# Routing layer 0's tokens unit by unit inside the mixing stage, with a fixed place per expert

**Profile.** The page is one execution under the profiler, slowest core; times in us unless marked ns, Lnnn a source line. Parts: engine busy times, 40 slices in busy tenths (PEclk is TensorE's granted clock), DMA queues, the critical chain, the costliest instruction groups (busy, mean ns, idle before and its releaser), DMA issues. The chain is left out here.

```text
span 1269.8 us, 27743 instructions
## 1 busy us (share of the span) xinstructions
PE 986.5 (78%) x8908; PEld 649.7 (51%) x8908; DVE 819.6 (65%) x1770; ACT 691.0 (54%) x1325; POOL 583.2 (46%) x793
## 2 busy tenths in 40 slices
PE   3789653999857988888882655199999599999987
PEld 1456431777753544444431333188888345555553
DVE  1565241767648999999943776133333699999992
ACT  1356343868614777677762454022222277777775
POOL 3467537011012565565551466411110367777775
PEclk9899776999995999999985676599999699999999
DMA  4321042578652222222201344456665112211111
GB/s 135 107 55 47 26 130 69 163 201 237 194 169 81 77 72 70 68 75 66 70 22 33 112 120 119 143 160 194 184 192 163 41 45 54 55 53 51 51 45 30
DMA packets 151735, 126.30 MB, mean 99 GB/s; under 512 B 23760, under 2 KB 134272, under 8 KB 151648
## 3 DMA queue, kind: packets, MB, share of 16 engines
q1 hardware_dynamic: 141904, 107.05, 29.6%
q0 software_dynamic: 8016, 17.71, 4.9%
q10 hardware_dynamic: 1728, 0.46, 0.2%
HBM read 77.83 MB, written 44.70 MB: 96 GB/s over the span
## 5 line engine op out<-in xcount | busy, mean ns | idle before, releaser
L2089 ACT ACTIVATE attend_probs<-attend_attend_ps 128x512 f32<-128x512 f32 x640 | 351.1, 600 | 161.9 <-PE attend_attend_ps L2163 154.5
L2163 PE MATMUL attend_attend_ps<-attend_q,attend_ks 50*128 50x512 f16 (+3 forms) x1024 | 236.9, 308 | 19.4 <-ACT attend_probs L2089 17.3
L2052 POOL TENSOR_SCALAR_AFFINE_SELECT attend_probs<-attend_probs 128x512 f32<-128x512 f32 x256 | 158.8, 638 | 159.4 <-ACT attend_probs L2089 158.5
L2131 PE MATMUL attend_attend_ps<-attend_ks,attend_q 48*128 48x512 f16 (+3 forms) x1024 | 191.2, 317 | 25.7 <-DMA attend_ks<-k_stack 16.4
L2176 PE MATMUL attend_attend_ps<-attend_probs,attend_vals 128*32 128x512 f32 (+3 forms) x2048 | 181.2, 451 | 0.0
L2258 DVE TENSOR_REDUCE attend_neg_max<-attend_attend_ps 128x2 f32<-128x1024 f32 x128 | 155.0, 1211 | 10.1 <-PE attend_attend_ps L2143 10.0
L2143 PE MATMUL attend_attend_ps<-identb,stairs 64*128 64x128 bf16 (+1 forms) x1280 | 144.2, 213 | 0.0
L2163 PEld LDWEIGHTS attend_attend_ps<-attend_q,attend_ks 50*128 50x128 f16 x1024 | 71.0, 94 | 116.0 <-ACT attend_probs L2089 93.1
L2260 DVE TENSOR_REDUCE attend_neg_max<-attend_attend_ps 128x2 f32<-128x768 f32 x128 | 121.8, 952 | 8.9 <-PE attend_attend_ps L2143 8.1
L2143 PEld LDWEIGHTS attend_attend_ps<-identb,stairs 64*128 64x128 bf16 x1280 | 105.8, 100 | 17.5 <-issue 4.7
L1800 DVE TENSOR_TENSOR experts_hidden<-experts_experts_ps,experts_gate 128x512 f32<-128x512 f32 x39 | 27.0, 692 | 136.0 <-ACT experts_gate L1779 136.0
(11 more groups left out here) (319 smaller groups left out, 1954.9 us busy)
## 6 DMA issues: line engine op xcount, KB each, us to landing
experts_w_in<-in_L_ffn_w_dram SPq DMA_DIRECT2D x78, 176.0 KB, 2.4
q_stack<-middle_parts SPq DMA_DIRECT2D x24, 256.0 KB, 3.5
k_stack<-middle_parts SPq DMA_DIRECT2D x24, 256.0 KB, 3.8
attend_q<-q_stack SPq DMA_DIRECT2D x64, 96.0 KB, 2.1
attend_ks<-k_stack SPq DMA_DIRECT2D x64, 96.0 KB, 2.2
middle_w_in<-in_L_ffn_W_dram SPq DMA_DIRECT2D x23, 256.0 KB, 2.6
middle_w_out<-in_L_ffn_W_dram SPq DMA_DIRECT2D x23, 256.0 KB, 3.3
experts_rows<-sorted POOLq DMA_DIRECT2D x39, 128.0 KB, 2.5
```

The source lines that it names most:

```text
L2052: pool.affine_select(out=block_, in_=block_, compare_op=ALU.is_ge, fill=0.0, base=0, pattern=[[0, GH], [1, P]], channel_multiplier=-1).the ...
L2089: act.activation(probs[:, u.par, 2 * c + side, :], ps[:, PROB + side, :], ACT.Exp, scale=SCALE ** -2)\
L2131: pe.matmul(ps[:, bank + side, col:col + (qt + 1) * P], q[rows(side, KR), g, pair, qt * P:(qt + 1) * P], ks[rows(side, KR), g, pair, 0:(qt ...
L2163: mm = pe.matmul(ps[:, PROB + side, col:col + S - kt * P], ks[rows(side, KM), g, pair, kt * P:(kt + 1) * P], q[rows(side, KM), g, pair, kt ...
```

**Starting point.**

| | us |
|---|---|
| median of three runs (1270.44 to 1271.68) | 1271.04 |
| the profiled execution, its own time | 1271.35 |
| its span in the trace | 1269.8 |
| PE busy (share of the span) | 986.5 (78%) |
| DVE busy | 819.6 (65%) |
| ACT busy | 691.0 (54%) |
| POOL busy | 583.2 (46%) |
| mix0 | about 14 to 162 |
| middle0 | about 163 to 378 |
| experts1 begins | about 814 |

**Task.**

```python
x = x + _L0_attn_ref(xn, ...) + _L0_ffn_ref(xn, ...)

# inside _L0_ffn_ref; D = 128, DF = 512, E = 8
y = _layer_norm(x + _mha(x, Wqkv, bqkv, Wo, bo), g1, be1)
z = _layer_norm(y + _moe(y, Wg, W1, b1, W2, b2), g2, be2)

def _moe(x, Wg, W1, b1, W2, b2):
    logits = xf @ Wg.T
    idx = jnp.argmax(logits, axis=-1)
    for e in range(E):
        m = (idx == e)[:, None].astype(xf.dtype)
        h = jax.nn.relu(xf @ W1[e] + b1[e])
        out = out + m * (h @ W2[e] + b2[e])
```

**Patch.** Layer 0 takes over layer 1's layout, and both layers share one sorted buffer of 144 tiles (18.9 MB). The whole buffer is cleared once, by nine DMAs that ScalarE issues in setup; the clearing of 31 tiles (4.1 MB) in mix0 and of the tails in middle1 goes. In mix0 a unit is routed and ranked right behind its logits, and POOL scatters unit t - 7 at the end of step t; units 6 and 7 are left to middle0. The mixing writes y straight to its final buffer. In middle0 DVE makes tables of each tile's expert and first row, POOL loads the tiles' rows by them, and tile n belongs to step 4 + n.

```diff
+FILLS = 9
+FILL = (E * PLACE // ROWS + SPARE) // FILLS
...
# setup, scalar engine
+            act.wait_ge(k.zero_set.sem, 1)
+            for n in range(FILLS):
+                first, m = n * FILL, FILL
+                act.dma_start(k.sorted[first * ROWS:(first + m) * ROWS, :].rearrange("(a p r) d -> p a (r d)", a=m, p=P),
+                              k.zeros[:, :].unsqueeze(1).broadcast_to([P, m, ROWS * D // P])).then_inc(k.zero_out.sem, 16)
             for n in range(4):
                 act.wait_ge(turned.sem, min(4 * n + 4, 14))
...
# mix0, sync engine
-                if 1 <= t.n < 4:
-                    sp.wait_ge(zero_set.sem, 1)
-                    for f in fills[t.n - 1::3]:
-                        fill(*f)
...
-                if active(t, 5, UNITS):
-                    keep(t - 5)
...
# mix0, gpsimd, at the end of a step
+                if active(t, 7, UNITS):
+                    pool.wait_ge(y_ready.sem, y_ready.done(t - 7))
+                    scatter_unit(pool, k, (t - 7).n)
...
# mix0, tensor engine, in logits(u)
+                if u.past(1):
+                    route_ranks(pe, k, u.n - 1, ps[:, PT, QT * E:2 * QT * E])
...
# mix0, vector engine
+                if active(t, 6, UNITS):
+                    route_choice(dve, then, k, (t - 6).n)
...
+                    if u.past(1):
+                        then(route_row_of(dve, k, u.n - 1, ps[:, PT, QT * E:2 * QT * E]))
                     dve.tensor_copy(k.logits[:, u.n * QT:(u.n + 1) * QT, :],
                                     ps[:, PT, 0:QT * E].rearrange("p (j e) -> p j e", j=QT)).then_inc(logits_done.sem, 1)
+                    if u.past(1):
+                        route_rows(dve, then, k, u.n - 1)
...
+def route_choice(dve, then, k, n):
+    logits, hot, ties = k.logits[:, n * QT:(n + 1) * QT, :], k.hot[:, n * QT:(n + 1) * QT, :], k.ties[:, :, :]
+    then(dve.tensor_reduce(k.best[:, :], logits, X_AXIS, ALU.max))
+    then(dve.tensor_tensor(ties, logits, k.best[:, :].unsqueeze(2).broadcast_to([P, QT, E]), ALU.is_equal))
+    then(dve.tensor_tensor(ties, ties, k.weight[:, :].unsqueeze(1).broadcast_to([P, QT, E]), ALU.mult))
+    then(dve.tensor_reduce(k.best[:, :], ties, X_AXIS, ALU.max))
+    then(dve.tensor_tensor(hot, ties, k.best[:, :].unsqueeze(2).broadcast_to([P, QT, E]), ALU.is_equal))
+    for j in range(QT):
+        following = k.ahead[:, n % 2, j + 1, :] if j < QT - 1 else k.ahead[:, (n + 1) % 2, 0, :]
+        ins = dve.tensor_tensor(following, k.ahead[:, n % 2, j, :], hot[:, j, :], ALU.add)
+        if j < QT - 1:
+            then(ins)
+    ins.then_inc(k.hot_done.sem, 1)
...
+def route_ranks(pe, k, n, rank):
+    pe.wait_ge(k.hot_done.sem, k.hot_done.done(n))
+    pe.matmul(rank, k.before[:, :], k.hot[:, n * QT:(n + 1) * QT, :].rearrange("p j e -> p (j e)"), start=True, stop=False)
+    return pe.matmul(rank, k.ones[:, :], k.ahead[:, n % 2, :, :].rearrange("p j e -> p (j e)"), start=False, stop=True)
...
+def scatter_unit(pool, k, n):
+    pool.wait_ge(k.rows_ready.sem, k.rows_ready.done(n))
+    if n == 0:
+        pool.wait_ge(k.zero_out.sem, 16 * FILLS)
+    for t in range(n * QT, (n + 1) * QT):
         done = k.scattered[0][t % 4]
         if t >= 4:
             pool.wait_ge(done.sem, t // 4 * 16)
-        pool.indirect_dma_start(k.sorted0, bass.IndirectOffsetOnAxis(ap=k.rank_row[:, t:t + 1], axis=0), k.y[:, t, :], None)\
+        pool.indirect_dma_start(k.sorted, bass.IndirectOffsetOnAxis(ap=k.rank_row[:, t:t + 1], axis=0), k.y[:, t, :], None)\
             .then_inc(done.sem, 16)
...
# middle1, sync engine
-            for e in range(E):
-                row = sp.value_load(k.tail_row[0:1, e:e + 1], min_val=e * PLACE, max_val=e * PLACE + T)
-                sp.dma_start(k.sorted1[bass.ds(row, ROWS), :].rearrange("(a p) d -> p a d", p=P), zeros[:, :, :])\
-                  .then_inc(tail_out.sem, 16)
-            sp.wait_ge(tail_out.sem, tail_out.done(0))
...
# middle0
-    FIRST_TILE = 3 * PARTS_OF_STEP
+    FIRST_TILE = PARTS_OF_STEP + 1
...
# middle0, gpsimd
-            pool.wait_ge(routing.rows_ready.sem, 1)
-            scatter(pool, k)
+            scatter_unit(pool, k, LAST - 1)
+            scatter_unit(pool, k, LAST)
+            pool.wait_ge(tables_ready.sem, 1)
             for done in k.scattered[0]:
                 pool.wait_ge(done.sem, NT // 4 * 16)
+            for n in range(RING):
+                load_rows(n)
+            for t, part, n in order:
+                if n >= 1 and tile(n + 3):
+                    load_rows(n + 3)
+                if part == 2 and row(t - 2):
+                    sine_products(t - 2)
...
# middle0, tensor engine
             def turn_rows(n):
-                pe.wait_ge(loaded[n % RING].sem, (n // RING + 1) * (LOADS * 16))
+                pe.wait_ge(rows_in[n % RING].sem, (n // RING + 1) * 16)
...
# middle0, vector engine
-            route_choice(dve, k, routing, ps[:, HID0, :], ps[:, HID0 + 1, :])
+            route_choice(dve, then, k, LAST)
+            dve.wait_ge(ranked.sem, 1)
+            then(route_row_of(dve, k, LAST, ps[:, HID0, 0:QT * E]))
+            route_rows(dve, then, k, LAST)
+            tile_tables(dve, then, k, table, 0, ps[:, HID0 + 1, 0:E], tables_ready)
```

More of the change, by code:

```diff
@@ L533, in gain_and_bias @@
                 pool.wait_ge(res_g_done.sem, res_g_done.done(u))
[L534 to L537, removed]
+                pool.tensor_tensor(k.y[:, u.n * QT:(u.n + 1) * QT, :], res_g[:, :, :], wide(k.row[:, R_BE1, :]), ALU.add)\
                     .then_inc(y_ready.sem, 1)
@@ L756, in _ @@
         def _(dve):
+            then = in_turn(dve, route_step)
             dve.tensor_scalar(same[:, :], k.batch_mask[:, :], 0.0, None, ALU.is_equal).then_inc(same_set.sem, 1)
@@ L803, in normalise @@
                 dve.tensor_tensor(rows, rows, sums[:, :].unsqueeze(2).broadcast_to([P, QT * MH, B]), ALU.mult).then_inc(normed.sem, 1)
+            route_start(dve, then, k)
             for t in steps:
@@ new lines, in _, with in_turn, then, route_start @@
+            dve.wait_ge(logits_done.sem, logits_done.done(UNITS - 1))
+def in_turn(eng, step):
+    steps = [0]
+    def then(instruction):
+        steps[0] += 1
+        instruction.then_inc(step.sem, 1)
+        eng.wait_ge(step.sem, steps[0])
+    return then
+def route_start(dve, then, k):
+    then(dve.tensor_scalar(k.weight[:, :], k.counted[:, 0:E], -1.0, float(E), ALU.mult, ALU.add))
+    then(dve.tensor_scalar(k.ahead[:, 0, 0, :], k.counted[:, 0:E], k.ident[:, 0:1], float(PLACE), ALU.mult, ALU.mult))
@@ L853, in scatter, with route_rows @@
+def route_rows(dve, then, k, n):
+    here = slice(n * QT, (n + 1) * QT)
+    then(dve.tensor_reduce(k.row_f[:, here], k.row_of[:, :, :], X_AXIS, ALU.add))
+    dve.tensor_copy(k.rank_row[:, here], k.row_f[:, here]).then_inc(k.rows_ready.sem, 1)
+def scatter_unit(pool, k, n):
[3 more added lines that the diff above has]
+    for t in range(n * QT, (n + 1) * QT):
         done = k.scattered[0][t % 4]
@@ L855, in scatter, with table_buffers @@
             pool.wait_ge(done.sem, t // 4 * 16)
-        pool.indirect_dma_start(k.sorted0, bass.IndirectOffsetOnAxis(ap=k.rank_row[:, t:t + 1], axis=0), k.y[:, t, :], None)\
+        pool.indirect_dma_start(k.sorted, bass.IndirectOffsetOnAxis(ap=k.rank_row[:, t:t + 1], axis=0), k.y[:, t, :], None)\
             .then_inc(done.sem, 16)
+def table_buffers(sb, layer):
+    b = Kept()
+    TL = TILES[layer]
+    b.total, b.filled = sb("total", [P, E]), sb("filled", [P, E, T // ROWS])
+    b.tiles, b.tiles_to, b.moved = sb("tiles", [P, E]), sb("tiles_to", [P, E]), sb("moved", [P, E])
+    b.passed, b.expert_f, b.start_f = sb("passed", [P, TL, E]), sb("expert_f", [P, TL]), sb("start_f", [P, TL])
+    return b
@@ new lines, in tile_tables @@
+def tile_tables(dve, then, k, b, layer, counted_ps, ready):
+    TL, MOST = TILES[layer], T // ROWS
+    then(dve.scalar_tensor_tensor(out=b.total[:, :], in0=k.counted[:, 0:E], scalar=-float(PLACE), in1=counted_ps,
+                                  op0=ALU.mult, op1=ALU.add))
+    then(dve.scalar_tensor_tensor(out=b.filled[:, :, :], in0=k.counted[:, 0:MOST].unsqueeze(1).broadcast_to([P, E, MOST]),
+                                  scalar=float(ROWS), in1=b.total[:, :].unsqueeze(2).broadcast_to([P, E, MOST]),
+                                  op0=ALU.mult, op1=ALU.is_lt))
+    then(dve.tensor_reduce(b.tiles[:, :], b.filled[:, :, :], X_AXIS, ALU.add))
+    then(dve.tensor_tensor_scan(b.tiles_to[:, :], k.ones[:, 0:E], b.tiles[:, :], 0.0, ALU.mult, ALU.add))
+    last = b.tiles_to[:, :].unsqueeze(1).broadcast_to([P, TL, E])
+    then(dve.tensor_tensor(b.passed[:, :, :], last, k.counted[:, 0:TL].unsqueeze(2).broadcast_to([P, TL, E]), ALU.is_le))
+    then(dve.tensor_reduce(b.expert_f[:, :], b.passed[:, :, :], X_AXIS, ALU.add))
+    then(dve.tensor_tensor(b.passed[:, :, :], b.passed[:, :, :], last, ALU.mult))
+    then(dve.tensor_reduce(b.start_f[:, :], b.passed[:, :, :], X_AXIS, ALU.max))
```

(98 more changed lines are left out.)

88 lines of the change are left out of this document (12 added, 76 removed).

**Estimate beforehand.** The prediction took PE to bound the second stage from its first tile on. It summed 1271 - 28 + 8 + 6 - 6 = 1251 us, 8 times in 10 between 1235 and 1266 us.

**After the run.** The edit cost 2.8% of the run time.

The kernel got slower: 1307.06 us (median of 8 runs, 1302.29 to 1307.62) against 1271.12 us before (median of 8 runs). The ratio is 1.0276, with a 95% interval of 1.0264 to 1.0288. The span of the profiled execution is 1305.5 us against 1269.8 us, 35.7 us more.

| stretch, from mark to mark | before, us | after, us | difference |
|---|---|---|---|
| start to the mixing's first load of x | 14.8 | 58.2 | +43.4 |
| mixing, to the second stage's first load | 147.7 | 165.5 | +17.8 |
| second stage, to the first attention's first matmul | 220.7 | 188.3 | -32.4 |
| first attention, to layer 1's first load of z | 298.4 | 305.9 | +7.5 |
| to the second experts' first PE work | 136.8 | 135.8 | -1.0 |

The account below looks back on a forecast made before the run.

Parts of the forecast that it names:

- The start: At the kernel's start: clearing 18.9 MB fills the queues for 55 us or more, first loads of x late, 6 us lost.
- The mixing: In the mixing: six units' scatters on POOL in its last steps and small dependent DVE operations, 8 us lost.
- The second stage: In the second stage: 8 scatters left instead of 32, tiles from step 4, end near 348 instead of 376 us, 28 us gained.
- a tail of 14 us: At the second stage's end: the last row's products, split and store hang behind the tile steps, some 14 us.
- the early start of the tiles: In the second stage: tiles begin at step 4, the first at about 182 us on the old time axis.
- The clearing of the tails ahead of the second experts: Ahead of the second experts: without 9 us of tail-clearing issues they start some 6 us earlier.
- The way named as the strongest to the other side: In the first five mixing steps: clearing saturates the DMA engines, 25 us lost, kernel at 1276 us; chance of slower 0.08.

**Why the prediction was wrong.**

The prediction was 1251 us, faster by 20 us; the kernel took 1307.06 us, slower by 36 us. It was the old time less 28 us in the second stage, plus 8 us in the mixing, plus 6 us for the clearing at the start, less 6 us ahead of the second experts. The step that failed most is the one on the start.

- **The start: predicted as 6 us lost, measured 43.4 us, and this is the main cause of the outcome.** The change clears 18.9 MB at the very start, by nine DMAs of 2 MB that ScalarE issues in setup ahead of its copies of the transposed weights. The prediction counted the traffic, 55 us of full DMA queues, and took it to run beside the mixing, so that only first loads would come late. In fact the issuing engine is held: its nine issues last 46.8 us, because its queue takes little more than one of these DMAs ahead (the first issue took 0.59 us, the second 3.42 us, the third 7.30 us) and each further issue waits for the drain. The weights' copies begin at 55.1 us instead of 8.25 us, and no engine may begin the mixing before setup is over. With the same bytes issued by SyncE, in pieces of 1 MB spread over six steps of the mixing, the kernel took 1269.5 us instead of 1307.1 us. With nine DMAs of half the size the issues took 21.9 us and the kernel 1279.7 us. In the kernel before, two DMAs of 1 MB were issued in 1.05 us: such a row shows a queue with room, not what an issue costs once it is full. The order alone, the same nine DMAs behind the weights' copies, was not tried.

- **The mixing: predicted as 8 us lost, measured 17.8 us.** The mechanism was right, the size was not: POOL's last gains now wait behind scatters. With the clearing in the mixing, taking all scatters out of that stage shortened it by 9.3 us, which is more than the whole term. Another 3.5 us are the first load of x, which reached DVE 9.5 us after its issue instead of 6.0 us, behind the last of the clearing. That leaves 5.0 us for DVE's routing and TensorE's ranking, by subtraction; it was not tried alone, and is little more than the 3.3 us by which the unchanged mixing differed between two traces.

- **The second stage: predicted as 28 us gained, measured 32.4 us.** The sum (tiles bound by PE that end 41 us earlier, then a tail of 14 us behind them) came out near. The last result came 168.0 us after the stage's first load instead of 212.5 us after it, 44.5 us earlier. The tail to the attention's first matmul is 20.3 us, but 8.1 us of such a tail had stood there before, which the sum left out, so 12.2 us are given back. One reason in it was idle, though: the early start of the tiles was counted as part of the gain. With tiles put back to step nine, and routing and scattering left in the mixing, the stage took 187.0 us against 187.2 us, and the kernel 1268.8 us against 1269.5 us. What was won is in the main the removal of 24 scatters from in front of the tiles; putting them back into this stage lengthened it by 28.9 us. That leaves 4.6 of the 33.5 us that the stage gained with the clearing in the mixing, which no run splits further.

- **The clearing of the tails ahead of the second experts: predicted as 6 us gained, measured 1.0 us.** The eight issues of 9 us ended at 806.3 us, but POOL's last scatter was issued at 805.0 us, and the experts' first load of rows follows it by 10.0 us before and 9.7 us after. The clearing ran beside the scatters, so its removal freed almost nothing.

- **The first attention: not in the prediction, measured 7.5 us lost.** The change adds TensorE instructions ahead of it, and with that moves the code of its loop in TensorE's instruction stream. In all five changed kernels whose code was not moved again the attention took 304.6 to 306.7 us instead of 298.4 us, with 30 fetches of TensorE's instructions in it. The kernel before, and the changed kernel with the loop moved once more, show 13. With 138 idle instructions ahead of it the attention took 297.5 us and the whole kernel, with the clearing in the mixing, 1259.75 us against 1271.37 us before. With 90 idle instructions put ahead of it into the kernel before, and 166 behind it, its attention took 304.9 us with 30 fetches. Where the blocks are fetched anew, each of the loop's two turns back begins with 2.5 to 3.4 us in which PE has nothing to execute. In the kernel after, PE then works at 0.50 of its clock for some 6 us more behind the first of them.

- **The way named as the strongest to the other side**, that the clearing saturates the DMA engines through the first mixing steps and costs 25 us there, named the right transfer and the wrong victim. With the clearing really put beside these steps the mixing took 4.8 us more than with it ahead of them. The 1276 us given for this way do not add up either: with 25 us in place of the 6 us the prediction's own terms give 1270 us.

The terms as measured give the difference of the spans, 35.7 us, but for rounding: 43.4 + 17.8 - 32.4 + 7.5 - 1.0 + 0.3 = 35.6 us.

On instruction fetches, the Trainium skill, page "Runtime: NRT & Kernel Launch", section "Instruction fetch mechanics", says that TensorE's instruction memory is a FIFO of 128 KiB, refilled in blocks of 16 KiB or 256 instructions. It also says that prefetch is purely sequential, and that a taken branch to a target outside the current window of two pages stalls until the target is fetched. The traces agree on the block, for 0.49 MB in 30 fetches is 16 KB each. They agree on the stall, for PE stalled at the loop's two turns back only where the loop's blocks were fetched anew. They do not agree on a window of two pages, and here the measurement decides. In the kernel before, one turn of the loop has about 1,645 instructions of TensorE, by the page's 256 to a block an estimate of over six blocks. It turned back at 505.4 and 573.6 us, and queue 8 shows no fetch between 499 and 646 us. How many blocks stay at most is not shown by a run here.

**What to carry to other kernels.**

A large DMA on an engine that also computes is a wait in that engine's program: before putting one ahead of needed work, compare its bytes with what its queue takes, since short issues of small DMAs say nothing about a full queue, and remember that the end of a phase spreads the wait to all engines. Where two rows of work share steps, an earlier start of one is worth nothing if the other then ends the stage alone, as it did here. And when a stage that the change does not touch gets slower, compare the instruction fetches and the waits for issue before looking for a cause in the data: a loop in a long unrolled program can be made faster or slower by what stands ahead of it.

**What the runs showed of the hardware that was not expected.**

- ScalarE's issue of a 2 MB DMA took 0.59 us when the queue was free and 5.94 us in the median once it was not; of a 1 MB DMA 2.66 us. Two DMAs of 1 MB went through in 0.59 and 0.61 us before the third was held for 3.00 us. The clearing from one constant tile ran at 339 to 387 GB/s once it was under way.
- SyncE's first three issues of 1 MB in a row took 2.47 us in the mixing, with its other DMAs around them, and none of its 18 took over 1.42 us, so pieces with room between them do not hold the issuer for long.
- The place of a loop's code in TensorE's stream was worth 6.5 us in the kernel before (298.4 against 304.9 us) and 7.8 us in the changed one (297.5 against 305.3 us), 0.5 to 0.6% of the kernel.
- An instruction of TensorE's that waits for what has long come still takes time: 90 of them at the end of a stage put the start of the next phase off by 5.6 us in the kernel before.
